# Expert token rows gathered two tiles ahead of the weights, with eight row buffers and the last chunk's sums placed elsewhere

## The diff under test

The row buffers `xg` become eight (NXG) instead of three. The rows of tiles 0 and 1 are gathered together, then those of tiles 2 and 3 before the weights of tile 2, and from then on the rows of tile i+2 are issued in front of the weights of tile i. In the last chunk `x1c` and `sst` move to the end of the shared memory, so that the second tile's gate/up weights lie clear of the sums: the first piece is issued right behind tile 0's weights, the other two and the first down piece after the last `up` job, the second down piece after the down job (2, 1), and none waits for the store of `x1c` any more. ScalarE's wait for that store before its first Silu goes too.

```diff
--- before.py
+++ after.py
@@ -43,6 +43,7 @@
 NPJ = PJOBS * NPAIR
 
 TURN_AT = 6
+NXG = 8
 NSWG = 5
 
 
@@ -272,16 +273,18 @@
         spot = core_end
         co_sb = place("co_sb", [128, NDT, D], BF16)
         bo_sb = place("bo_sb", [128, D], F32)
-        x1c = place("x1c", [128, 4, D], F32)
         xn2r = place("xn2r", [128, 4, D], BF16)
         xn2T = place("xn2T", [128, NDT, 512], BF16)
         swg = [place(f"swg{i}", [128, 2, NDT, 128], BF16) for i in range(NSWG)]
-        late_at = spot
         swd = [place(f"swd{i}", [128, NFS, 256], BF16) for i in range(2)]
         sprod = place("sprod", [128, NFS, 512], BF16)
         gth = place("gth", [128, 2, 512], BF16)
         ghs = place("ghs", [128, 2, 512], BF16)
+        sst_at = spot
         sst = [place(f"sst{i}", [128, 2, 256], F32) for i in range(4)]
+        x1c_at = spot
+        x1c = place("x1c", [128, 4, D], F32)
+        shared_end = spot
         assert spot <= 229344, spot
 
 
@@ -297,19 +300,19 @@
             egu[1].append(place(f"egu1{k}", [128, 2, NDT, n * 128], BF16))
         for k, (f0, n) in enumerate(DN_CUT):
             edn[1].append(place(f"edn1{k}", [128, n, D], BF16))
-        xg = [place(f"xg{s}", [128, D], BF16) for s in range(3)]
-        assert spot <= late_at
-        spot = late_at
         xeT = [place(f"xeT{i}", [128, NDT, TS], BF16) for i in range(2)]
         eprod = [place(f"eprod{i}", [128, NFT, TS], BF16) for i in range(2)]
         egs = place("egs", [128, 2, TS], BF16)
         yst = [place(f"yst{i}", [128, D], F32) for i in range(4)]
 
+        xg = [place(f"xg{s}", [128, D], BF16) for s in range(NXG)]
+        assert spot - (NXG - 4) * 2 * D <= x1c_at and spot <= shared_end, (spot, x1c_at)
+
         assert (NT - 2) % 2 == 1
         spot = core_end
         acc = [place(f"acc{i}", [128, D], F32) for i in range(4)]
         yk = [[place(f"yk{i}{k}", [128, D], F32) for k in range(2)] for i in range(4)]
-        assert spot <= late_at
+        assert spot <= core_end + 67584
 
 
         psS = [En(nc.psum_tensor(f"psS{i}", [128, 1024], F32)) for i in range(2)]
@@ -354,7 +357,7 @@
         tab_ok, ypos_ok = sem("tab_ok"), sem("ypos_ok")
         egu_in = [[sem(f"egu_in{b}{k}") for k in range(len(GU_CUT))] for b in range(2)]
         edn_in = [[sem(f"edn_in{b}{k}") for k in range(len(DN_CUT))] for b in range(2)]
-        xg_in = [sem(f"xg_in{s}") for s in range(3)]
+        xg_in = [sem(f"xg_in{s}") for s in range(NXG)]
         xtr, xe_ev = sem("xtr"), sem("xe_ev")
         g_mm, u_mm, g_silu, prod_ev = sem("g_mm"), sem("u_mm"), sem("g_silu"), sem("prod_ev")
         down, y_ev = sem("down"), sem("y_ev")
@@ -481,11 +484,11 @@
             def load_tokens(i):
                 for s in range(NSUB):
                     m = NSUB * i + s
-                    if m >= 3:
-                        e.wait_ge(xtr, m - 2)
+                    if m >= NXG:
+                        e.wait_ge(xtr, m - NXG + 1)
                     e.indirect_dma_start(
-                        out=xg[m % 3][:], out_offset=None, in_=xs,
-                        in_offset=bass.IndirectOffsetOnAxis(ap=xidx[:, i, s:s + 1], axis=0)).then_inc(xg_in[m % 3], 16)
+                        out=xg[m % NXG][:], out_offset=None, in_=xs,
+                        in_offset=bass.IndirectOffsetOnAxis(ap=xidx[:, i, s:s + 1], axis=0)).then_inc(xg_in[m % NXG], 16)
 
             scatter(LAST)
 
@@ -497,23 +500,32 @@
             for k in range(len(DN_CUT)):
                 load_expert_dn(0, k)
 
+            load_expert_gu(1, 0)
+
             e.wait_ge(tab_ok, 2)
             e.wait_ge(sc_st, 16 * 8 * NCH)
-            e.wait_ge(fill, fill_value(LAST, "up", NFS - 1))
+            e.wait_ge(slot_ev, slot_value(LAST, "up", NFS - 1))
+            for i in range(4):
+                e.wait_ge(sst_st[i], 16 * 2 * LAST)
             load_tokens(0)
-            for k in range(len(DN_CUT)):
-                load_expert_dn(1, k)
+            load_tokens(1)
+
+            for k in range(1, len(GU_CUT)):
+                load_expert_gu(1, k)
+            load_expert_dn(1, 0)
+            e.wait_ge(fill, fill_value(LAST, "down", 2, 1))
+            load_expert_dn(1, 1)
 
             e.wait_ge(acc_st, 16 * NCH)
-            for k in range(len(GU_CUT)):
-                load_expert_gu(1, k)
-            load_tokens(1)
+            load_tokens(2)
+            load_tokens(3)
             for i in range(2, NT):
+                if 4 <= i + 2 < NT:
+                    load_tokens(i + 2)
                 for k in range(len(GU_CUT)):
                     load_expert_gu(i, k)
                 for k in range(len(DN_CUT)):
                     load_expert_dn(i, k)
-                load_tokens(i)
 
 
             e.wait_ge(ypos_ok, 1)
@@ -844,14 +856,14 @@
             def token_tiles(i):
                 for s in range(NSUB):
                     m = NSUB * i + s
-                    e.wait_ge(xg_in[m % 3], 16 * (m // 3 + 1))
+                    e.wait_ge(xg_in[m % NXG], 16 * (m // NXG + 1))
                     if m >= 2:
                         e.wait_ge(xe_ev, m - 1)
                     else:
                         e.wait_ge(*free_at[m % 2])
                     for dt in range(NDT):
                         ins = e.transpose(psPb[m % 2][:, dt * 128:(dt + 1) * 128],
-                                          xg[m % 3][:, dt * 128:(dt + 1) * 128], identB[:])
+                                          xg[m % NXG][:, dt * 128:(dt + 1) * 128], identB[:])
                     ins.then_inc(xtr, 1)
 
             token_tiles(0)
@@ -962,8 +974,6 @@
                     e.wait_ge(g_mm, j + 1)
                     if j >= 2:
                         e.wait_ge(prod_ev, j - 1)
-                    if j == 0:
-                        e.wait_ge(acc_st, 16 * NCH)
                     e.activation(egs[:, j % 2, :], psGU[(2 * j) % 4][:, 0:TS], AF.Silu).then_inc(g_silu, 1)
```

## What the kernel has to compute

```python
x = x + attn(_layernorm(x), wq_c, wk_c, wv_c, wo_c)       # 16 heads of 64
# ffn, on _layernorm(x): E, K, F = 8, 2, 1408; NS = 2; SCALE = 2.5
scores = jax.nn.softmax(x @ gate_w.T, axis=-1)
topk_w, topk_i = jax.lax.top_k(scores, K)
topk_w = topk_w / (topk_w.sum(-1, keepdims=True) + 1e-20) * SCALE
g = silu(einsum('td,edf->etf', x, w_gate)) * einsum('td,edf->etf', x, w_up)
expert_out = einsum('etf,efd->etd', g, w_down)
y = einsum('te,etd->td', combine, expert_out)
return y + (silu(x @ sw_gate) * (x @ sw_up)) @ sw_down    # x + this
```

## The kernel as it stood

| | before |
|---|---|
| median of 3 runs | 2813.97 us (2809.27 to 3032.16) |
| the profiled execution | 2812.57 us, span 2811.0 us (slowest core, 3) |
| spans of the 8 cores | 2759.8 to 2811.0 us |
| TensorE busy | 2313.0 us, 82% |
| ScalarE busy | 1402.1 us, 50% |
| VectorE busy | 725.2 us, 26% |
| GpSimd busy | 343.7 us, 12% |
| DMA | 394.90 MB, mean 140 GB/s |
| the queue of GpSimd (q0) | 138.50 MB, 29.0% of the 16 engines |
| chain that ended last | PE 65%, DMA 16% (of it `xg<-xs,xidx` 8% of the span), ACT 7%, DVE 5% |

### One profiled run, no edit

One profiled execution on the slowest core, in us unless ns is written; L12 is line 12 of the kernel. 1 busy time (PEld: TensorE's weight loads), 2 busy tenths in 40 slices (PEclk: granted clock), 3 DMA queues, 4 the chain that ended last, 5 costly groups with the idle time before them and its releaser, 6 DMA issues.

```text
span 2811.0 us, 57497 instructions; the slowest of 8 cores (2759.8 to 2811.0 us)
## 1 busy us (share of the span) xinstructions
PE 2313.0 (82%) x22232; PEld 1369.9 (49%) x22232; DVE 725.2 (26%) x1483; ACT 1402.1 (50%) x1454; POOL 343.7 (12%) x392
## 2 busy tenths in 40 slices
PE   5799989959899988999889977869599677997910
PEld 3555555534345543455434633547467455775700
DVE  6433222303221132212222034112122122222233
ACT  4566555669799998999989931001011000110100
POOL 2100000010110002000020101012112111221021
PEclk9899999979999999999999989889899888998965
DMA  9487999383433634334342527655915938127177
GB/s 240 131 158 147 161 161 164 106 242 144 157 113 97 183 118 148 116 106 143 132 146 103 155 52 181 167 128 134 197 53 108 180 89 153 61 62 153 38 247 246
DMA packets 121059, 394.90 MB, mean 140 GB/s; under 512 B 45008, under 2 KB 54240, under 8 KB 103392
## 3 DMA queue, kind: packets, MB, share of 16 engines
q0 software_dynamic: 69872, 138.50, 29.0%
q1 hardware_dynamic: 50928, 252.73, 26.4%
HBM read 635.36 MB, written 127.53 MB: 271 GB/s over the span
## 4 chain that ended last, share of the span: by engine, by line
PE 65%; DMA 16%; ACT 7%; DVE 5%; issue 4%; another core or an unknown queue 1%; SPq 0%; POOL 0%; DVEq 0%; ACTq 0%; POOLq 0%
PE psO L727 10%; PE psS L821 10%; PE psP L793 9%; DMA xg<-xs,xidx 8%; PE psO L893 8%; ACT PT L950 6%; PE psS L870 6%; PE psS L876 5%; PE psP L800 4%; PE psP L688 4%; PE psP L684 4%; DMA out<-acc 3%; PE psP L680 2%; DMA QTp<-qd 2%; DMA swg<-swgub 1%
## 5 line engine op out<-in xcount | busy, mean ns | idle before, releaser
L950 ACT ACTIVATE PT<-psS,consts 128x1024 bf16<-128x1024 f32 x1024 | 1198.3, 1209 | 295.1 <-PE psS L821 243.7
L821 PE MATMUL psS<-QTp,KTp 64*128 64x512 bf16 x2048 | 407.8, 394 | 75.7 <-ACT PT L950 45.7
L967 ACT ACTIVATE egs<-psS 128x256 bf16<-128x256 f32 x253 | 94.7, 383 | 729.2 <-PE psS L870 724.0
L727 PE MATMUL psO<-Vp,PT 128*128 128x65 bf16 x8192 | 437.4, 197 | 25.6 <-DVE orow L1051 17.2
L727 PEld LDWEIGHTS psO<-Vp,PT 128*128 128x128 bf16 x8192 | 312.6, 99 | 266.4 <-issue 266.4
L793 PE MATMUL psP<-xn2T,swg 128*128 128x512 bf16 x1408 | 392.0, 394 | 33.0 <-DMA swg<-swgub 20.4
L821 PEld LDWEIGHTS psS<-QTp,KTp 64*128 64x128 bf16 x2048 | 101.2, 93 | 391.1 <-issue 376.1
L870 PE MATMUL psS<-xeT,egu 128*128 128x256 bf16 x2024 | 263.8, 274 | 14.6 <-ACT egs L967 13.5
L876 PE MATMUL psS<-xeT,egu 128*128 128x256 bf16 x2024 | 263.2, 273 | 0.0
L893 PE MATMUL psO<-edn,eprod 128*128 128x512 bf16 x1012 | 229.8, 388 | 2.5 <-DVE eprod L1287 1.0
L870 PEld LDWEIGHTS psS<-xeT,egu 128*128 128x128 bf16 x2024 | 197.1, 98 | 48.2 <-issue 20.3
(11 more groups left out here) (155 smaller groups left out, 1395.0 us busy)
## 6 DMA issues: line engine op xcount, KB each, us to landing
swg<-swgub SPq DMA_DIRECT2D x88, 512.0 KB, 4.6
xs<-zero SPq DMA_DIRECT2D x16, 2048.0 KB, 19.6
Vp<-vd SPq DMA_DIRECT2D x24, 1040.0 KB, 8.1
KTp<-kd SPq DMA_DIRECT2D x24, 1024.0 KB, 6.1
yd<-yst SPq DMA_DIRECT2D x46, 512.0 KB, 2.6
swd<-swdnb SPq DMA_DIRECT2D x16, 1408.0 KB, 7.4
xst<-xf SPq DMA_DIRECT2D x8, 2048.0 KB, 14.7
swgub<-swgu POOLq DMA_DIRECT2D x22, 512.0 KB, 36.9
```

Source lines behind the costliest of these rows:

```text
L727: ins = e.matmul(psO[:, 512 * h + 65 * qb:512 * h + 65 * qb + 65], PT[:, u % 4, 512 * h + 128 * qb:512 * h + 128 * qb + 128], Vp[n % 2][:, ...
L821: ins = e.matmul(psS[u % 2][:, 512 * h:512 * h + 512], KTp[b][rows, kt * 128:(kt + 1) * 128], QTp[b][rows, qsl], start=True, stop=True, ti ...
L950: e.activation(PT[:, u % 4, :], psS[u % 2][:], AF.Exp, bias=C_M12, scale=C_EIGHTH).then_inc(ex, 1)
L967: e.activation(egs[:, j % 2, :], psGU[(2 * j) % 4][:, 0:TS], AF.Silu).then_inc(g_silu, 1)
```

## Forecast, written ahead of the run

It took TensorE's expert-stage waits for rows queued behind new experts' weights as the cost: 144 us to gain, less 10, 8 and 6 us given back, net 120 us. Forecast 2,692 us, range 2,662 to 2,735.

## On the chip

Change in run time: -3.4%.

| | before | after |
|---|---|---|
| median | 2811.62 us (2802.86 to 3032.16, 4 runs) | 2725.78 us (2702.58 to 2814.96, 4 runs) |
| ratio | 1 | 0.9658, 95% interval 0.9581 to 0.9735 |

What follows compares the result with a forecast made beforehand.

Steps and rivals of the forecast that it cites:

- The mechanism: Expert stage: rows wait only behind a new expert's weights; issued two tiles ahead, 124.7 us of TensorE waits go.
- The slow restarts: Expert stage, behind each wait for rows: about 2 us of slow TensorE restart saved, 14 us in all.
- The wait for weights at adjacent experts: Expert stage, where two adjacent tiles both change expert: 10 us given back as waits for weights.
- The strongest counter-case: Expert stage: transfers bind, row waits return as weight waits, about 2,800 us; chance 0.05 within 2%, 0.01 slower.
- The last chunk: Before the expert tiles: more weight traffic meets the shared weights' loads, 8 us given back.
- the end of the first tile's waits: Start of expert stage: besides rows, the 5.6 us wait for ScalarE goes with its guard on the sums' store.
- another core becoming the slowest: Whole kernel: 6 us given back because a different core can become the slowest.

Runs made afterwards that it cites:

- the repeated run: The whole change once more, unaltered, beside the other variants on the same chip: 2718.11 us, ratio 0.9643 to the kernel before.

## Review

### Why the prediction was right, and where its sum was off

The forecast was 2,692 us, a gain of 120 us, within 2,662 to 2,735 us; measured were 2725.78 us and, by the ratio, a gain of 96 us.

**The mechanism held.** The prediction was that TensorE waits for gathered rows only because they are queued behind the weights of a new expert, and that putting them in front removes the wait whole. Before, a core waited 121.2 us for rows on average (99.9 to 136.8); after, no core waited for them. The order of issue is the main cause of the gain: with the rows moved ahead, the eight buffers this needs and nothing else changed, the kernel took 2706.1 us, ratio 0.960 to the kernel before, against 0.964 for the whole change; with everything but that order (eight buffers, early second tile) it took 2807.4 us, ratio 0.996. The Trainium skill, "DMA: Bandwidth & Descriptors", section "Two DMAs through the same engine are not ordered", says that the descriptors within one queue of one transfer engine start in order; the rows of this case agree, as the 0.5 MB of rows landed 41.26 us after their issue while a new expert's weights were ahead of them.

**The slow restarts were priced about right.** Some 2 us for each wait, 14 us, had been added because the down product behind a wait took 10.68 instead of 9.67 us. On core 5 the expert stage fell by 144.2 us (848.3 to 704.1), of which 135.8 us are the waits for rows and 5.1 us the first Silu, less 11.7 us of new wait: 15 us are left, an estimate of the restarts, as all that no named wait explains is in it. On the slowest core 9.8 us were left (121.8 us less, against 124.7 of rows and 2.7 of waits for Silu, minus 15.4 of new waits). New waits bring restarts of their own: behind core 3's longest new one, 9.2 us, the down product took 11.49 us instead of 9.66 at a granted clock of 0.82 (2244 to 2256 us). Before the change, in a stretch of 20 us of which TensorE was busy for 0.35 us, the granted clock was 0.64 of the full 2.4 GHz, a mean of its two levels, 1.2 and 2.4 GHz; in stretches of full tiles it was 1.00. The Trainium skill, "TensorE: Matmul & The Clock Gate", section "What's actually happening", says that the idle state is the slower one and that activity releases it, which agrees.

**The wait for weights at adjacent experts was undersized.** It was named as the price of the pair of tiles that both change expert, at 10 us. The mean core waited 17.9 us for weights, the slowest 15.4: 1.0 us at its first such pair and 14.4 us at the second (2.7 and 2.5 us for gate/up weights, 9.2 us for down weights). How a pair of new experts fills the queue is visible in the chain of core 3 after the change (start us, us, what):

```profile
1984.98 9.67 PE psO L905 x44
...
1995.40 0.34 POOL edn L479
...
1996.66 49.79 DMA edn<-wdn,widx
...
2046.69 9.66 PE psO L905 x44
```

The down weights are issued as soon as their buffer is free, the second piece at 1996.66 us, and land 49.79 us later, 1.0 us after TensorE could have started on them; at the next pair they were 9.2 us late. The transfers run full in this stretch and TensorE hardly waits, as the windows show (busy of each engine, clock, DMA share, GB/s; the first line is the last chunk):

```profile
1820.00:1840.00 20.00, 8.46 (x68) 6.85 (x66) 1.37 (x2) 0.00 (x0) 0.00 (x0) 0.71 0.99 206
2000.00:2040.00 40.00, 39.16 (x321) 30.43 (x320) 10.62 (x23) 6.31 (x17) 7.99 (x9) 1.00 1.00 184
```

At 2000 to 2040 us the DMA share is 1.00 with TensorE 39.16 of 40 us busy: the two are now overlapped, where before they took turns. The strongest counter-case, that the bytes bind and the wait only changes its name, was right for 18 of 121 us and no more; on cores 3 and 5, which were read tile by tile, these waits come where adjacent tiles take new experts.

**The last chunk was the term that failed.** It was priced at 8 us for more weight traffic beside the shared weights' loads. It cost 18.6 us on the mean core (204.2 to 222.8) and 22.2 us on the slowest. The row of the profile is the landing of the 1408 KB shared down load, 12.5 us before and 23.6 after, while the weights' queue moved 20.45 MB instead of 14.16; waits for shared weights rose from 30.4 to 44.2 us, and in the 20 us around the longest of them the granted clock was 0.71. That the early weights do this, and not the new layout of the buffers, is shown from both sides: with the rows ahead but the second tile's loads as before, the last chunk took 205.1 us; with the new layout but the second tile's weights held back to the middle of the down jobs, it took 197.5 us.

**The early second tile is a wash.** The prediction counted the end of the first tile's waits as gain in full. It is there: with the second tile's weights early, but from the third tile on the old order, the expert stage became 31.4 us shorter. But the last chunk pays 19.0 us of it, and with the rows already ahead, the early weights bring 13.4 us in the expert stage (729.7 to 716.3) and cost 17.7 us before it (205.1 to 222.8). Held back to the middle of the down jobs instead, the weights cost 13.4 us in the expert stage and nothing in the last chunk, which took 197.5 us, 6.7 us less than before the change: by the stages that is 12 us better than the change as it is, which the totals (2706.6 and 2718.1 us) allow but do not show.

**The sum on the slowest core.** Predicted net 120 us: 144 minus 10, 8 and 6 for another core becoming the slowest. Measured on core 3, slowest before and in the repeated run: expert stage 121.8 us less, last chunk 22.2 us more, attention's end 5.5 us later, tail 0.5 us more, together 93.6 us. Of the 26 us that are missing the last chunk explains 14, the weights 5, the smaller restarts 4 and the smaller gain at the Silu waits 3: the wait of 5.6 us before the first Silu went, but TensorE waited 4.4 us for another, when ScalarE stood for 7.7 us without a releaser that the profile shows. The 6 us for another core were not needed, and cover the 6 us of attention and tail. The 5.5 us of attention have no cause in the change; its end moved by up to 18 us between runs of one chip.

### What to carry to other kernels

On a queue that carries large and small loads, ask for each small load what is in front of it when it is needed: here 0.5 MB waited for 8.7 MB, and moving its issue in front was worth 4% of the kernel, one tile of distance did as well as two, and more buffers in the old order left 99.6 of 121.2 us of wait. Price an early load by what it meets: 6.3 MB more on one queue nearly doubled the landing time of a load on the other, and gave back what it won. When parts of a change are judged, compare stage lengths in the trace core by core; the totals of two variants here differ by less than the same code varies.

### What the runs showed of the hardware beside that

Two queues share the transfer engines so that a load on the quiet one still pays: the `swd` load's landing went from 12.5 to 23.6 us when the other queue's traffic grew from 14.16 to 20.45 MB and its own only from 8.65 to 9.31 MB. The Trainium skill, "DMA: Bandwidth & Descriptors", section "Queues, rings and completion order", has each engine taking turns between queues packet by packet, which would fit; no run here tells by what share. With all engines full, the rate counted in bytes written was 176 to 206 GB/s in the windows read, weights converted from float32 on the way.

With the rows ahead, ScalarE stopped at times, and the profile shows no releaser. Between 1780 and 2530 us ScalarE's stops came to 5.4, 4.8, 4.0 and 10.7 us on cores 0 to 3 with the whole change, to 6.5, 11.1, 6.7 and 14.2 us with the rows ahead alone, and to none on cores 4 to 7; on the other chip, with the rows one tile ahead, cores 4 to 7 had them (2.6, 5.1, 1.2 and 7.8 us) and cores 0 to 3 none. In the kernel before, and with the early second tile alone, ScalarE had none on any core. The cause was not tried.

The start of the last attention product, behind code that no variant changed, lay between 1621.7 and 1639.4 us on core 3, and at 1604.4 us in the run with rows one tile ahead. In that run's profiled execution core 5 ended last, in all others core 2 or 3. That goes with the chip and not with the order of the rows: it was run on another chip, where the kernel before also ended last on core 4 or 5 in its three fastest executions. What sets this was not tried.
